# Per-window sums of edge messages as high and low f32r parts in a graph network's last stream

## The edit

The shift matrices and the window ring become f32r. ScalarE's copy now makes the high part of a window, and a new VectorE step, evac_lo, subtracts it from the PSUM bank to make the low part; the bank is free once that is done. Each f32 product of a tile becomes two f32r products, with the high and with the low part. The window ring has four slots in place of five. The normalised rows of the node stream use the expert stream's buffer YM in place of their own, with two more waits; E1 has one slot in place of two, and the constants CV lie in a part of TM.

```diff
--- before.py
+++ after.py
@@ -42,6 +42,7 @@
 RU = 6
 RP = 3
 RW = 5
+RV = 4
 RN = 8
 NV = 131
 VN = 64
@@ -1646,6 +1647,7 @@
             if i % 3 == 0 or i == NJ:
                 w = (i - 1) // 3
                 put(("evac", w), 0.3)
+                put(("evac_lo", w), 0.5)
                 waiting.extend(ready_after(w))
         for t in late:
             put(("add", t), 0.6)
@@ -1861,15 +1863,14 @@
     b.OT = sb("OT", [P, 2, 512], F32R)
     b.ROW = sb("ROW", [P, RO, 512], BF16)
     b.NDW = sb("NDW", [P, RN, 16], F32R)
-    b.WIN = sb("WIN2", [P, RW, 264])
-    b.OS = sb("OS2", [P, 4, P])
-    b.E1 = sb("E1", [P, 2, 4, 16])
+    b.WIN = [sb("WIN2h", [P, RV, 264], F32R), sb("WIN2l", [P, RV, 264], F32R)]
+    b.OS = sb("OS2", [P, 4, P], F32R)
+    b.E1 = sb("E1", [P, 4, 16])
     b.fb1 = sb("gb1", [P, 8])
     b.g2c = sb("g2c", [P, 2])
     b.b2c = sb("b2c", [P, 2])
     b.RI = sb("RI", [P, 2, D])
     b.RD = sb("RD", [P, 4, 8])
-    b.Yt = sb("Yt9", [P, 2, D])
     b.TY = sb("TY9", [P, 512])
     b.YT = [sb("YT9h", [P, 2, 512], F32R), sb("YT9l", [P, 2, 512], F32R)]
     b.TF = sb("TF9", [P, 2, 256])
@@ -1879,7 +1880,6 @@
     b.brr = sb("brr", [P, 8])
     b.BO3 = sb("BO3", [24, D], F32R)
     b.bom = sb("bom", [24, 2])
-    b.CV = sb("CV", [P, 10, 16])
     b.SCL = sb("SCL", [P, 2, 16])
     b.BIA = sb("BIA", [P, 2, 16])
     b.YM = sb("YtM", [P, 4, D])
@@ -1887,6 +1887,7 @@
     b.H = [[sb("H1h", [P, 2, 512], F32R), sb("H1l", [P, 2, 512], F32R)],
            [sb("H2h", [P, 2, 512], F32R), sb("H2l", [P, 2, 512], F32R)]]
     b.TM = sb("TFm", [P, 2, 512])
+    b.CV = b.TM[:, 1, 256:416].rearrange("p (a n) -> p a n", a=10)
     b.LG = sb("LG", [P, 4, 8])
     b.LM = sb("LM", [P, 4])
     b.WE = sb("WE", [P, 2, 4, 8])
@@ -2024,7 +2025,7 @@
             n = len(TW[t])
             if t:
                 on.wait_ge(S.tile_mm, t)
-            sp.dma_start(b.OS[:, 0:n, :].rearrange("p a n -> p (a n)"), c.osd[t][:, 0:P * n]).then_inc(S.shift, 16)
+            sp.dma_start(b.OS[:, 0:n, :].rearrange("p a n -> p (a n)").bitcast(F32), c.osd[t][:, 0:P * n]).then_inc(S.shift, 16)
         elif step == "fetch_self":
             t, = x
             if t >= RA:
@@ -2144,7 +2145,8 @@
             if t:
                 on.wait_ge(S.sums, t)
             for i, w in enumerate(TW[t]):
-                ins = pe.matmul(PB[1][:, 0:264], b.OS[:, i, :], b.WIN[:, w % RW, :], start=(i == 0), stop=(w == TW[t][-1]))
+                pe.matmul(PB[1][:, 0:264], b.OS[:, i, :], b.WIN[0][:, w % RV, :], start=(i == 0), stop=False)
+                ins = pe.matmul(PB[1][:, 0:264], b.OS[:, i, :], b.WIN[1][:, w % RV, :], start=False, stop=(w == TW[t][-1]))
             ins.then_inc(S.tile_mm, 1)
             tiles_done = t + 1
         elif step == "turn_rows":
@@ -2154,7 +2156,7 @@
             bank(to)
             for kk in range(2):
                 for i in range(len(half)):
-                    ins = pe.transpose(PB[to][:, 256 * kk + P * i:256 * kk + P * i + P], b.Yt[:, i, P * kk:P * kk + P],
+                    ins = pe.transpose(PB[to][:, 256 * kk + P * i:256 * kk + P * i + P], b.YM[:, i, P * kk:P * kk + P],
                                        c.ident[:, :])
             ins.then_inc(S.rows_t, 1)
             free[to] = (S.rows_out, h + 1)
@@ -2286,9 +2288,9 @@
         elif step == "evac":
             w, = x
             on.wait_ge(S.edge_mm, min(3 * w + 3, NJ))
-            if w >= RW:
-                on.wait_ge(S.tile_mm, tiles_of(w - RW)[1] + 1)
-            a.copy(b.WIN[:, w % RW, :], PB[2][:, 0:264]).then_inc(S.evac, 1)
+            if w >= RV:
+                on.wait_ge(S.tile_mm, tiles_of(w - RV)[1] + 1)
+            a.copy(b.WIN[0][:, w % RV, :], PB[2][:, 0:264]).then_inc(S.win_hi, 1)
         elif step == "mom_b":
             g, = x
             sl = slice(LGROUPS[g][0], LGROUPS[g][-1] + 1)
@@ -2418,13 +2420,12 @@
             rowhot(*x)
         elif step == "weight":
             j, = x
-            q = j % 2
             on.wait_ge(g_in(S, j % RP), 64 * (j // RP + 1))
             on.wait_ge(S.nd_mm, j + 1)
-            v.tensor_tensor(b.E1[:, q, :, :], b.G[:, j % RP, :, 256:272], PB[1][:, 0:64].rearrange("p (u c) -> p u c", u=4),
+            v.tensor_tensor(b.E1[:, :, :], b.G[:, j % RP, :, 256:272], PB[1][:, 0:64].rearrange("p (u c) -> p u c", u=4),
                             ALU.mult).then_inc(S.factor, 1)
             on.wait_ge(S.factor, j + 1)
-            own.mark(v.tensor_tensor(b.G[:, j % RP, :, 256:264], b.E1[:, q, :, 0:8], b.E1[:, q, :, 8:16], ALU.max))
+            own.mark(v.tensor_tensor(b.G[:, j % RP, :, 256:264], b.E1[:, :, 0:8], b.E1[:, :, 8:16], ALU.max))
             weights_done = own.n
         elif step == "weigh":
             j, = x
@@ -2443,6 +2444,13 @@
             hk = AR[:, t % RA, :].rearrange("p (h d) -> p h d", h=8)
             on.wait_ge(slot_in(S, t), 16 * (t // 4 + 1))
             v.tensor_tensor(hk, hk, c.DEN[:, t, :].unsqueeze(2).to_broadcast([P, 8, 32]), ALU.mult).then_inc(S.weighed_self, 1)
+        elif step == "evac_lo":
+            w, = x
+            on.wait_ge(S.win_hi, w + 1)
+            if w >= RV:
+                on.wait_ge(S.tile_mm, tiles_of(w - RV)[1] + 1)
+            v.tensor_tensor(b.WIN[1][:, w % RV, :], PB[2][:, 0:264], b.WIN[0][:, w % RV, :].bitcast(F32),
+                            ALU.subtract).then_inc(S.evac, 1)
         elif step == "add":
             t, = x
             on.wait_ge(S.tile_mm, t + 1)
@@ -2485,10 +2493,13 @@
             own.done(v.reciprocal(c.RSTD[:, sl], c.TMPC[:, sl]))
         elif step == "rows":
             h, = x
+
             if h:
                 on.wait_ge(S.rows_t, h)
+            if LGROUP_OF[LHALVES[h][0]]:
+                on.wait_ge(S.xrows_t, 2 * LGROUP_OF[LHALVES[h][0]])
             for i, k in enumerate(LHALVES[h]):
-                ins = norm(v, b.Yt[:, i, :], AR[:, k % RA, :], k, c.MEAN, c.RSTD)
+                ins = norm(v, b.YM[:, i, :], AR[:, k % RA, :], k, c.MEAN, c.RSTD)
             ins.then_inc(S.rows, 1)
         elif step == "rows_lo":
             h, = x
@@ -2525,6 +2536,7 @@
             L, r, n = len(tiles), g % 2, P * len(tiles)
             lg = b.LG[:, 0:L, :]
             if s == 0:
+                on.wait_ge(S.rows_t, LHALF_OF[tiles[-1]] + 1)
                 if g:
                     on.wait_ge(S.xrows_t, 2 * g)
                 for i, k in enumerate(tiles):
@@ -2617,7 +2629,7 @@
 
 def last_layers(nc, c, A, out):
     S = named(nc, c, "last", "dve consts g_in0 g_in1 g_in2 g_in3 g_in4 g_in5 nd_in0 nd_in1 nd_in2 nd_in3 nd_in4 nd_in5 nd_in6 nd_in7 row_in0 row_in1 hot_in0 hot_in1 hot_in2 rowhot "
-                             "nd_mm factor product high weighed edge_mm evac shift tile_mm sums self_in0 self_in1 self_in2 self_in3 "
+                             "nd_mm factor product high weighed edge_mm win_hi evac shift tile_mm sums self_in0 self_in1 self_in2 self_in3 "
                              "weighed_self x_in0 x_in1 res_in0 res_in1 res_add var std rows rows_t rows_out rows_hi rows_lo "
                              "hid gelu ht_hi ht_lo out_ffn taken xvar xstd bn_var bn_std affine router xrows xrows_t "
                              "xrows_hi xrows_lo logit_mm logit centred expd share share_t share_out bo_mm bo_add "
```

## What the kernel has to compute

```python
h = (xn @ W).reshape(N, HEADS, HEAD_DIM)
a_src = jnp.einsum('nhd,hd->nh', h, att_src)
a_dst = jnp.einsum('nhd,hd->nh', h, att_dst)
e = jax.nn.leaky_relu(a_src[src] + a_dst[dst], NEG_SLOPE)
emax = jax.ops.segment_max(e, dst, num_segments=N)
ee = jnp.exp(e - emax[dst])
denom = jax.ops.segment_sum(ee, dst, num_segments=N)
alpha = ee / denom[dst]
msg = h[src] * alpha[:, :, None]
agg = jax.ops.segment_sum(msg, dst, num_segments=N)
out = agg.reshape(N, HEADS * HEAD_DIM) + xn @ W_res + bias
out = layer_norm(out, ln2_g, ln2_b)
ff = gelu_tanh(out @ ffn_w1 + ffn_b1) @ ffn_w2 + ffn_b2
# then eight experts of three products each, weighted by a softmax router
```

## The kernel as it stood

| what | value |
|---|---|
| median of three runs | 3424.87 us (3414.09 to 3438.55) |
| the profiled execution | 3436.07 us, span 3434.4 us, mean granted clock 0.905 |
| TensorE busy (PE; its weight loads are PEld) | 2808.3 us, 82% of the span |
| VectorE busy (DVE) | 2169.7 us, 63% |
| ScalarE busy (ACT) | 1528.9 us, 45% |
| GpSimd busy (POOL) | 1733.1 us, 50% |
| window sums in the last stream | 1616.5 to 3241.5 us |
| tiles' products, L2147 | 324 records, 1652.2 to 3246.7 us |

### One profiled run, no edit

How to read it: one execution, slowest core, us unless ns; L and a number is a source line. 1 busy time by engine, 2 the same in 40 slices (tenths; PEclk the granted TensorE clock), 3 DMA queues, 4 the chain that set the end, 5 groups by cost and what they waited for, 6 DMA issues and landing times.

```text
span 3434.4 us, 51615 instructions
## 1 busy us (share of the span) xinstructions
PE 2808.3 (82%) x17241; PEld 2500.8 (73%) x17241; DVE 2169.7 (63%) x5133; ACT 1528.9 (45%) x2928; POOL 1733.1 (50%) x1691
## 2 busy tenths in 40 slices
PE   8457777777877777675568999999999999999998
PEld 7346666676766656665567888889888898898887
DVE  9434454444544445664566787887878877878754
ACT  5112222222322224243235666666656666566665
POOL 0466665656666663264665455544554545554100
PEclk9879888889989999687669999999999999999999
DMA  3655454545555553057677776777767767677544
GB/s 94 191 152 178 140 166 145 156 148 168 163 157 159 156 158 116 1 168 209 188 213 239 225 238 207 247 214 226 242 204 235 242 202 238 217 228 232 164 124 138
DMA packets 369271, 625.87 MB, mean 182 GB/s; under 512 B 86045, under 2 KB 237599, under 8 KB 368995
## 3 DMA queue, kind: packets, MB, share of 16 engines
q1 hardware_dynamic: 290659, 407.24, 37.4%
q0 software_dynamic: 75168, 211.78, 21.7%
q10 hardware_dynamic: 3168, 3.42, 0.3%
HBM read 508.86 MB, written 113.37 MB: 181 GB/s over the span
## 4 chain that ended last, share of the span: by engine, by line
PE 33%; DVE 12%; issue 6%; ACT 4%; another core or an unknown queue 1%; DMA 1%; SPq 0%; DVEq 0%; ACTq 0%
PE PB L116 25%; DVE WGl L2439 2%; DVE G L2433 2%; PE PB L2147 2%; PE PB L2120 2%; PE PB L2122 2%; PE PB L2135 1%; DVE XR L2601 1%; DVE H1l L2589 1%; ACT WGh L2285 1%; PE PB L2182 1%; ACT TFm L2358 1%; DVE AR L2471 1%; DMA RI<-resd 0%
## 5 line engine op out<-in xcount | busy, mean ns | idle before, releaser
L2091 POOL DMA_INDIRECT G<-tab,SRCL x784 | 862.4, 1100 | 775.5 <-DVE WGl L2439 559.5
L899 POOL DMA_INDIRECT G<-tab,SRCL x782 | 771.9, 987 | 465.8 <-issue 223.9
L2358 ACT ACTIVATE TFm<-PB,BIA,SCL 128x512 f32<-128x512 f32 (+1 forms) x416 | 312.8, 752 | 290.6 <-PE PB L116 223.9
L931 PE MATMUL PB<-G,OR 128*128 128x257 f32 x782 | 271.1, 431 | 99.2 <-DMA G<-tab,SRCL 47.5
L116 PE MATMUL PB<-H1h,MW 128*128 128x512 f32 (+1 forms) x832 | 301.6, 403 | 31.9 <-DVE H1l L2589 22.4
L116 PE MATMUL PB<-MW,H2h 128*128 128x256 f32 x1568 | 300.1, 289 | 16.8 <-DVE H2l L2589 13.9
L2285 ACT CAST WGh<-G 128x1056 fp32r<-128x1056 f32 x196 | 210.4, 1073 | 227.4 <-DVE G L2433 138.0
L116 PE MATMUL PB<-YTMh,MW 128*128 128x512 f32 (+1 forms) x832 | 287.6, 395 | 6.7 <-ACT TF L2323 6.7
L116 PEld LDWEIGHTS PB<-MW,H2h 128*128 128x128 f32 x1568 | 246.4, 192 | 26.1 <-DVE H2l L2589 16.9
L2120 PE MATMUL PB<-WGh,OR 128*128 128x264 f32 x784 | 225.7, 314 | 46.2 <-DVE WGl L2439 34.2
L932 PE MATMUL PB<-G,OR 128*128 128x257 f32 x782 | 261.1, 418 | 0.0
(11 more groups left out here) (345 smaller groups left out, 7853.9 us busy)
## 6 DMA issues: line engine op xcount, KB each, us to landing
MW<-msplit SPq DMA_DIRECT2D x312, 512.0 KB
ord<-OR SPq DMA_DIRECT2D x392, 128.0 KB
OR<-ord SPq DMA_DIRECT2D x196, 256.0 KB
ROW<-relrow SPq DMA_DIRECT2D x196, 128.0 KB
G<-tab,SRCL POOLq DMA_INDIRECT x1566
msplit<-FWs SPq DMA_DIRECT2D x68, 256.0 KB
tab<-ACC SPq DMA_DIRECT2D x7, 896.0 KB, 7.4
resd<-RSG SPq DMA_DIRECT2D x49, 128.0 KB, 2.4
```

What stands on the lines that cost most here:

```text
L899: po.indirect_dma_start(b.G[:, u % RU, q, 0:256], None, c.tab0, bass.IndirectOffsetOnAxis(ap=c.SRCL[:, 2 * u + q:2 * u + q + 1].bitcast(U3 ...
L931: pe.matmul(PB[w % 2][:, 0:257], b.OR[:, u % RH, 0, :], b.G[:, u % RU, 0, :], start=first, stop=False)
L2091: po.indirect_dma_start(b.G[:, j % RP, u, :], None, c.tab1, bass.IndirectOffsetOnAxis(ap=c.SRCL[:, 4 * j + u:4 * j + u + 1].bitcast(U32), ...
L2358: a.activation(b.TM[:, m, 0:n], PB[of][:, 0:n], ACT.Relu, bias=b.BIA[:, l, q:q + 1], scale=b.SCL[:, l, q:q + 1]).then_inc(relu, 1)
```

## On the chip

Slower: a run takes 1.6% more time than it did.

The changed kernel took 3479.38 us (median of 9 runs, 3463.86 to 3505.73), the kernel before 3424.24 us (median of 10). The ratio is 1.0157, 95% interval 1.0124 to 1.0190: 55 us slower, where 12 us faster was forecast, and outside the range. The profiled execution took 3475.97 us, its span is 3474.3 us.

What follows compares the result with a forecast made beforehand. TensorE was taken to bound the last stream, busy 379.74 of 400 us, VectorE behind at 318.39. Gain 23 us, less 7 for the subtraction's work and 4 for its place and wait: 12 us gained, 3413 us, range 3393 to 3438.

Steps and rivals of the forecast that it cites:

- Two f32r products of 0.12 us in place of two records of 0.222 us: Tile products on TensorE, 1776 to 3242 us: 286 records of L2147 each save 0.10 us, 29 us in all.
- 78% of that time is on the chain of waits: L2147 has 50 of its 63.5 us on the chain, so 23 of 29 us are gained at the end.
- The subtraction works 27 us on VectorE: One new VectorE subtraction for each of 66 windows, 0.415 us each, 27 us in all; 7 us reach the end.
- 4 us for the subtraction's place in VectorE's order: The subtraction stands ahead of VectorE's next weighing and waits for ScalarE's copy: 4 us lost, an estimate without a row.
- The share of VectorE's work that the prediction put on the chain, 26%: VectorE's costliest line, L2439, has 56 of 212.5 us on the chain; used to put 7 us of subtraction at the end.
- Ring of four and shared buffers: Window ring and shared buffers: their waits are for steps far back and should cost nothing.
- The strongest way to the other side: VectorE stands at each subtraction for TensorE and ScalarE, 0.7 us for 66 windows: loss about 30 us, 3455 us; slower: 0.06.

## Looking back

### Why the prediction was wrong

The cause of the slowdown: the new subtraction makes VectorE, which took its steps in order, stand until ScalarE has come to its copy of the window, and ScalarE comes late because it has other steps ahead of it. In the changed kernel VectorE waited there 135.6 us, in 56 of 66 cases. The bare wait at that place, with f32 products and no subtraction, cost 1.18% (40 us), and with the cheap products and no low part 1.07% (37 us), of 1.57% in all: 68 to 75% of it. Those two kernels have four runs each; by the plain quotients of the medians the wait costs 1.3% and 1.1%. With the same subtraction moved behind the step that makes the next unit's low parts it waited 13.6 us, and the kernel took 0.9970 of the time before. The added subtraction on a scratch buffer, waiting for nobody, cost about 0.4% (13 us), which is not clear of nothing. The PSUM bank that is held longer was not the cause: by the profile no product of the changed kernel was released last by the subtraction. The kernel with everything but the subtraction (1.0009), the wait (1.0107) and the work (1.0039) multiply to 1.0156, against 1.0157 measured; with intervals of 0.2 to 0.5% on each, so close a match is partly luck.

Point by point:

- *Two f32r products of 0.12 us in place of two records of 0.222 us save 29 us of TensorE.* Right: between a kernel with f32 and one with f32r products and all else alike, TensorE's busy time in the last stream fell by 34 us, from 1662.82 to 1628.96 us (29 us were reckoned for 286 of the 324 records, which is 33 us for all). The Trainium skill, page "FP8 and Floating Point Precision", section "TensorE Precision Notes", gives a true FP32 product four passes through the array; the trace agrees, with 2 x 0.222 = 0.444 us for an f32 product and 0.12 us for an f32r one, a factor of 3.7.
- *78% of that time is on the chain of waits, so 23 us are gained at the end.* Wrong, and the first of two steps that failed. The cheap products without the subtraction gave 1.0009 (0.9990 to 1.0027), the same kernel with f32 products 1.0010. A line's share of the chain says where the chain ran, not what comes out when that line shrinks. The same 34 us came back as TensorE's idle time in a stream of the same 1842 us. My reading is that other chains were almost as long; the trace shows the idle time, not that. TensorE was busy for 95% of a stretch, and still 34 us of its work could go without the end moving.
- *The subtraction works 27 us on VectorE, of which 7 us reach the end.* Work 66 x 0.432 = 28.5 us, right; the end felt about 13 us, with an interval that holds 7 and also 0.
- *4 us for the subtraction's place in VectorE's order and its wait for ScalarE.* The second and main step that failed, by a factor of nine or ten: 37 to 40 us. No row stood behind the 4 us, though the trace of before had one. Its 66 window copies started on average 2.5 us after the modelled end of the window's last product (51 of them over 1 us, 165 us in all), read from its timeline. ScalarE came late to nearly every window, and whoever needs this copy at once waits for it. That is far more than 4 us, and more than the 0.7 us a window of the alternative below. Not all of such a wait reaches the end: of 135.6 us, 40 did, or 30%. The share of VectorE's work that the prediction put on the chain, 26%, would have made 35 us of it, an estimate that may fit by luck, since the same kind of share failed for the products.
- *Ring of four and shared buffers cost nothing.* Right, 1.0010 (0.9986 to 1.0034).
- *The strongest way to the other side: VectorE stands at each subtraction, 0.7 us on the chain for each of 66 windows, which gives 3455 us.* This mechanism is what happened, with 40 us / 66 = 0.6 us each; what VectorE stood for was ScalarE, not TensorE: in one window of the changed kernel TensorE's sum was complete near 2441.3 us and ScalarE's copy ran at 2445.5. The alternative missed the time because it left the 23 us of gain in the sum. The stated range ended at 3438 us and left it out, at a chance of 0.06 for slower.

What stays open: with the subtraction moved, the kernel came out at 0.9970, while the cheap products (1.0009) and the added work (1.0039) multiply to 1.0048. The move also changed how the three streams interleave, and the work then falls on other moments of VectorE. Which of the two gives the further 0.8%, or whether the cheap products do gain in that order, was not tried apart.

The row that hinted at ScalarE's lateness, in the group view of before by form for 1776 to 3242 us: the copy waited for the window's products only 2.9 us in 57 cases, so it nearly always found its input ready.

```profile
...
L2291 ACT COPY WIN<-PB 128x264 f32<-128x264 f32 x57 | 21.3, 374 | 4.0 <-PE PB L2122 2.9 <-remote 1.1
...
```

### What to carry to other kernels

Before you give an in-order engine a step that needs another engine's result, look how the producer fares. Where its instruction hardly ever waits for its own input, it may be running behind; measure it by the time from the end of the producer's input to its start, here 2.5 us on average. This tells that the producer is late, not what the consumer pays: with the subtraction moved the copy hardly waited either (8.1 us in 11 cases), and yet VectorE waited only 13.6 us for it. The consumer's place decides. Put such a step where it is needed, not where it becomes possible; here moving it a few steps back cut 135.6 us of waiting to 13.6. And before a saving is booked because its line is on the chain of waits, ask which other chain ends just as late; a kernel with the cheap operation alone, which leaves out the work that comes with it, answers that in one run.

### What the runs showed of the hardware

- Nothing here was a surprise of the chip itself; it was one of order. The nearest to one: in the profile a wait with no instruction of its own is booked to whatever comes behind it. In the kernel that has a bare wait for ScalarE's window copy in place of the subtraction, ten kinds of VectorE instruction show as waiting for that copy, up to 5.9 us at a time, though none of them uses it.
